# A second layer written anew at the end of a fused state-space kernel: centring by one matrix, norms folded, loads and statistics taken into the main loop

### What is the reference?

```python
xn = _layernorm(x)
x = x + L0_attn(xn) + L0_ffn(xn)          # 8 groups of Mamba heads, a gated FFN of 1792
xn = _layernorm(x)
x = x + L1_attn(xn) + xn @ (W * mask).T   # the "linear" product, 512 x 512

def L1_attn(x):
    h = x @ Win.T + bin                    # 512 -> DIM = 64
    for p in range(DEPTH):                 # DEPTH = 4, one after the other
        y = silu(layernorm(h, l1w, l1b))
        y = sconv(y)                       # complex decay: in the kernel cos/sin rows and scans
        h = h + y * scl
        y = layernorm(h, l2w, l2b)
        y = silu(y @ w1.T + b1)            # 64 -> 256
        h = h + y @ w2.T + b2
    return layernorm(h, lnlw, lnlb) @ Wout.T + bout
```

### What was edited?

- The second layer's weights are loaded in the last pass of the loop (`load_tail`), and the mask's product, the first four tiles' statistics and their norms move into the loop's last pass or its end. The last out product is in two halves with the square sums between them.
- The norm multiplies by a centring matrix (identity minus mean) instead of the mean matrix, ScalarE squares straight out of PSUM, and the affine of a norm is folded: into the bias and scale of the two activations, into `w1` and `b1`, into `wout` and an output bias that GpSimd adds.
- cos and sin rows are one [2, 256] operand; GpSimd's two products in a depth are on VectorE. Loops over depths are unrolled, and copies of a depth's weights and rows fall away.
- The linear product of a depth is in the first norm and the convolution only; the FFN of a depth reads PSUM twice (tanh and biased value), over four pairs of banks.
- In the loop, one `scores` and two `add_out` of VectorE stand elsewhere in the pass. Ahead of the loop, the second half of the transposes and dt's chain stand in other FFN steps, and a gate product is earlier.

```diff
+            def load_tail(t):
+
+                sp.wait_ge(S["x_done"], XT * (PAIRS - 1) + t)
+                if t == 4:
+                    sp.dma_start(lin_w[:], lin_wT.rearrange("(k p) n -> p k n", p=128)).then_inc(S["lin_loaded"], 16)
+                elif t == 5:
+                    sp.dma_start(lin_mask[:], lin_maskT.rearrange("(k p) n -> p k n", p=128)).then_inc(S["lin_loaded"], 16)
+                    for dst, src in ((w1_all[:], w1T), (w2_all[:], w2T), (wout[:], wout_T), (bout_row, bout)):
+                        sp.dma_start(dst, src).then_inc(S["w_loaded"], 16)
+                else:
+                    for dst, src in ((win[:], win_T.rearrange("(k p) n -> p k n", p=128)), (cmat[:], mean_mat)):
+                        sp.dma_start(dst, src).then_inc(S["w_loaded"], 16)
...
-            for dst, src in ((lin_w[:], lin_wT.rearrange("(k p) n -> p k n", p=128)), (trig[:], trig_d),
-                             (lin_mask[:], lin_maskT.rearrange("(k p) n -> p k n", p=128)),
-                             (win[:], win_T.rearrange("(k p) n -> p k n", p=128)), (mean_w[:], mean_mat),
-                             (w1_all[:], w1T), (w2_all[:], w2T), (wout[:], wout_T), (bout_row, bout)):
-                sp.dma_start(dst, src).then_inc(S["l1_loaded"], 16)
-            for j in range(TT):
-                sp.wait_ge(S["out_ready"], j + 1)
+            sp.dma_start(trig[:], trig_d).then_inc(S["trig_loaded"], 16)
+            for i, j in enumerate(OUT_TILES):
+                sp.wait_ge(S["out_ready"], i + 1)
...
-            for c in (CT - 2, CT - 1):
-                add_squares(PAIRS - 1, c)
-                split_o(PAIRS - 1, c)
+            add_squares(PAIRS - 1, CT - 2)
+            split_o(PAIRS - 1, CT - 2)
+            split_o(PAIRS - 1, CT - 1)
+            add_squares(PAIRS - 1, CT - 1)
             power(PAIRS - 1)
...
-            with pool.Fori(0, DEPTH) as l:
+            for l in range(DEPTH):
                 power(2 * l)
-                pool.wait_ge(S["row_ready"], l + 1)
-                for s in range(2):
-                    pool.wait_ge(S["z_done"], 2 * l + s + 1)
-                    nc.gpsimd.tensor_tensor(hxq[:, s, :], hv[:, s, :], row[:, 1, :], ALU.mult).then_inc(S["xq_done"], 1)
-                for s in range(2):
-                    pool.wait_ge(S["vr_done"], 2 * l + s + 1)
-                    nc.gpsimd.tensor_tensor(hvr[:, s, :], hvr[:, s, :], row[:, 1, :], ALU.mult).then_inc(S["y2_done"], 1)
                 power(2 * l + 1)
+                if l == 0:
+                    pool.wait_ge(S["bt_ready"], 1)
+                for j in (2 * l, 2 * l + 1):
+                    pool.wait_ge(S["lin_added"], j + 1)
+                    nc.gpsimd.tensor_tensor(total[:, j, :], total[:, j, :], bias_o[:], ALU.add).then_inc(S["bias_added"], 1)
             power(2 * DEPTH)
...
+            def half_silu(l):
+
+                for s in range(2):
+                    act.wait_ge(S["n_done"], 4 * l + s + 1)
+                    nc.scalar.activation(htz[:, s, :], hn[:, s, :], ACT.Tanh, scale=lhalf[:, l, 0:1], bias=lhalf[:, l, 1:2]).then_inc(S["tz_done"], 1)
+                    nc.scalar.activation(hv[:, s, :], hn[:, s, :], ACT.Identity, scale=lpar_all[:, l, 0:1], bias=lpar_all[:, l, 1:2]).then_inc(S["v_done"], 1)
+
+            def hidden_tanh(l, s, f):
+
+                i = 4 * l + 2 * s + f
+                if f == 0:
+                    act.wait_ge(S["up_done"], i + 1)
+                else:
+                    act.wait_ge(S["fv_done"], 2 * l + s + 1)
+                up = PS[:, UP[s][f]:UP[s][f] + 2, 0:SEQ]
+                nc.scalar.activation(halves(fft[:, s, f, :]), up, ACT.Tanh, scale=0.5, bias=b1p[:, 1, 2 * l + f:2 * l + f + 1]).then_inc(S["ht_done"], 1)
+                if f == 0:
+                    nc.scalar.activation(halves(ffv[:, s, f, :]), up, ACT.Identity, bias=b1p[:, 0, 2 * l + f:2 * l + f + 1]).then_inc(S["hv_done"], 1)
...
-                        tap(d, q, 1)
-                        if after_first:
-                            add_out(o, e, 2)
-                        tap(d, q, 2)
-                        if after_first:
-                            add_out(o, e, 3)
-                        tap(d, q, 3)
+                        for n in (1, 2, 3):
+                            tap(d, q, n)
                         gate(d, c)
...
                         scores(d, c - 1, 0)
+                        if c == 2:
+                            scores(d, c - 1, 1)
                         tap(d, q, 1)
                         low_y(d, c - 2)
                         tap(d, q, 2)
-                        scores(d, c - 1, 1)
+                        if c > 2:
+                            scores(d, c - 1, 1)
                         tap(d, q, 3)
                         gate(d, c)
                     silu(d, q)
+                    if last and q in (5, 6):
+                        if q == 5:
+                            dve.wait_ge(S["o_added"], 4 * d)
+                        tile_statistics(2 * q - 10)
+                        tile_statistics(2 * q - 9)
+                    elif last and q in (7, 8):
+                        if q == 7:
+                            statistics(0, 4)
+                            dve.wait_ge(S["lin_loaded"], 32)
+                        else:
+                            dve.wait_ge(S["w_loaded"], 96)
+                            nc.vector.tensor_tensor(cmat[:], ident[:], cmat[:], ALU.subtract).then_inc(S["cmat_ready"], 1)
+                        ks = slice(2 * q - 14, 2 * q - 12)
+                        nc.vector.tensor_tensor(lin_w[:, ks], lin_w[:, ks], lin_mask[:, ks], ALU.mult).then_inc(S["l1_masked"], 1)
+                    if c == 2 and after_first:
+                        add_out(o, e, 2)
+                        add_out(o, e, 3)
...
+            def normalize2(j):
+                if j >= 4:
+                    dve.wait_ge(S["ln2T_done"], j - 3)
+                if j % 2 == 0:
+                    dve.wait_ge(S["rstd1_ready"], (1, 1, 2, 3)[j // 2])
+                nc.vector.tensor_scalar(xn2_t[j % 4], total[:, j, :], mean_var[:, j, 0:1], norm_s[:, 1, j:j + 1], ALU.subtract, ALU.mult).then_inc(S["xn2_made"], 1)
+
             y_sum(e, CT - 2)
             gated(e, CT - 2)
             scores(e, CT - 1, 0)
             scores(e, CT - 1, 1)
             low_y(e, CT - 2)
-            dve.wait_ge(S["o_added"], 4 * e)
-            tile_statistics(0, TT // 2, S["bn2_done"])
             y_sum(e, CT - 1)
             gated(e, CT - 1)
+            normalize2(0)
+            normalize2(1)
             low_y(e, CT - 1)
-            dve.wait_ge(S["l1_loaded"], 144)
-            nc.vector.tensor_tensor(lin_w[:], lin_w[:], lin_mask[:], ALU.mult).then_inc(S["l1_masked"], 1)
+            normalize2(2)
+            normalize2(3)
             mean_square(e)
-            for j in range(4):
+            for j in range(3):
                 add_out(1, e, j)
-
-            dve.wait_ge(S["o_added"], 4 * PAIRS)
-            statistics(S["bn2_done"], S["aggr2_done"], S["var2_ready"], first=TT // 2)
-            dve.wait_ge(S["rstd1_ready"], 1)
...
+                dve.wait_ge(S["o_added"], 4 * e + j + 1)
+                tile_statistics(4 + j)
+                if j == 1:
+                    statistics(4, 6)
+            normalize2(4)
+            normalize2(5)
+            add_out(1, e, 3)
+            dve.wait_ge(S["o_added"], 4 * e + 4)
+            tile_statistics(7)
+            statistics(6, 8)
...
+            normalize2(6)
+            normalize2(7)
             for s in range(2):
                 dve.wait_ge(S["h0_done"], s + 1)
-                nc.vector.tensor_scalar(hs[:, s, :], PS[:, 4 + s, 0:SEQ], blp[:, 0:1], None, ALU.add).then_inc(S["h0_ready"], 1)
...
-            def affine(n, w, b):
-                for s in range(2):
-                    dve.wait_ge(S["yn_done"], 2 * n + s + 1)
-                    nc.vector.tensor_scalar(hv[:, s, :], hv[:, s, :], w, b, ALU.mult, ALU.add).then_inc(S["v_done"], 1)
+                    nc.vector.tensor_tensor(hn[:, s, :], hn[:, s, :], PS[:, 2 + s, 0:SEQ], ALU.mult).then_inc(S["n_done"], 1)
...
+            def hidden(l, s, f):
+
+                dve.wait_ge(S["ht_done"], 4 * l + 2 * s + f + 1)
+                if f == 0:
+                    dve.wait_ge(S["hv_done"], 2 * l + s + 1)
+                else:
+                    dve.wait_ge(S["fv_done"], 2 * l + s + 1)
+                nc.vector.scalar_tensor_tensor(out=ffh[:, s, f, :], in0=fft[:, s, f, :], scalar=1.0, in1=ffv[:, s, f, :], op0=ALU.add, op1=ALU.mult).then_inc(S["hh_done"], 1)
+
+            def hidden_biased(l, s):
+                dve.wait_ge(S["up_done"], 4 * l + 2 * s + 2)
+                nc.vector.tensor_scalar(halves(ffv[:, s, 1, :]), PS[:, UP[s][1]:UP[s][1] + 2, 0:SEQ], b1p[:, 0, 2 * l + 1:2 * l + 2], None, ALU.add).then_inc(S["fv_done"], 1)
...
                 norm(2 * l)
-                affine(2 * l, lpar[:, 0:1], lpar[:, 1:2])
-
```

(168 more changed lines are left out.)

373 lines of the change are left out of this document (171 added, 202 removed).

### Where does the old version spend its time?

One profiled execution on the slowest core, in us unless ns is written; L12 is line 12 of the kernel. 1 busy time (PEld: TensorE's weight loads), 2 busy tenths in 40 slices (PEclk: granted clock), 3 DMA queues, 4 the chain that ended last, 5 costly groups with the idle time before them and its releaser, 6 DMA issues.

```text
span 1921.0 us, 26936 instructions
## 1 busy us (share of the span) xinstructions
PE 1831.7 (95%) x9444; PEld 1407.7 (73%) x9444; DVE 1360.1 (71%) x1909; ACT 1163.5 (61%) x2394; POOL 771.3 (40%) x694
## 2 busy tenths in 40 slices
PE   7999999999999999999999999999999999995877
PEld 5767877778777777777777777777777777774343
DVE  6565447687778777876877687768777877774655
ACT  3434347676758676766676667667676867662231
POOL 4511233355236433633463356245534643232211
PEclk9999999999999999999999999999999999997888
DMA  4223442444234333423442444234323533222001
GB/s 135 89 82 115 143 142 88 127 128 136 83 121 144 104 105 129 146 88 114 136 149 75 122 138 147 67 127 141 123 83 121 157 97 98 88 77 81 1 0 44
DMA packets 172640, 205.95 MB, mean 107 GB/s; under 512 B 11617, under 2 KB 116449, under 8 KB 172386
## 3 DMA queue, kind: packets, MB, share of 16 engines
q1 hardware_dynamic: 172514, 204.32, 33.7%
HBM read 200.35 MB, written 3.93 MB: 106 GB/s over the span
## 4 chain that ended last, share of the span: by engine, by line
PE 74%; DVE 11%; issue 7%; ACT 4%; POOL 2%; DMA 1%; SPq 1%; POOLq 0%; DVEq 0%; ACTq 0%
PE PS L1260 21%; PE PS L1316 17%; PE PS L1270 14%; PE PS L1303 8%; PE PS L1231 6%; DVE acc L957 4%; PE PS L1242 3%; PE PS L1281 2%; DVE total L1002 2%; ACT acc L623 1%; DVE E L972 1%; POOL small L356 1%; POOL lstat L512 1%; DVE yn_lo L991 1%; PE PS L1291 1%
## 5 line engine op out<-in xcount | busy, mean ns | idle before, releaser
L957 DVE SCALAR_TENSOR_TENSOR acc<-PS,par_all,acc 128x510 f32<-128x510 f32 (+2 forms) x480 | 356.1, 742 | 206.5 <-ACT acc L623 204.6
L643 ACT ACTIVATE E<-csb,bias_t 128x256 f32<-128x256 f32 (+1 forms) x1024 | 381.1, 448 | 91.0 <-PE PS L1303 88.7
L325 POOL TENSOR_TENSOR wo_lo<-wo_raw,wo_hi 128x512 fp32r<-128x512 f32 x128 | 164.3, 1284 | 500.7 <-ACT wo_hi L667 500.7
L972 DVE TENSOR_TENSOR E<-E,cbm 128x768 f32<-128x768 f32 x256 | 297.0, 1165 | 0.0
L1260 PE MATMUL PS<-xn_hi,wx_hi 128*128 128x512 f32 x640 | 266.2, 416 | 5.2 <-DVE acc L957 5.2
L1260 PE MATMUL PS<-xn_lo,wx_hi 128*128 128x512 f32 x640 | 251.2, 393 | 0.0
L1260 PE MATMUL PS<-xn_hi,wx_lo 128*128 128x512 f32 x640 | 250.6, 392 | 0.0
L343 POOL TENSOR_TENSOR sqsum<-sqsum,sq 128x512 f32<-128x512 f32 x112 | 147.5, 1317 | 178.5 <-ACT sq L662 178.5
L1270 PE MATMUL PS<-xn_hi,wg_hi 128*128 128x512 f32 x512 | 210.3, 411 | 0.0
L1303 PE MATMUL PS<-E,xT 128*64 128x256 f32 (+1 forms) x2048 | 199.3, 334 | 8.1 <-DVE E L972 7.2
L1316 PE MATMUL PS<-wo_hi,yn_hi 128*128 128x512 f32 x512 | 203.3, 397 | 3.1 <-POOL wo_lo L325 3.1
(11 more groups left out here) (169 smaller groups left out, 3388.3 us busy)
## 6 DMA issues: line engine op xcount, KB each, us to landing
csb<-cs_rows SPq DMA_DIRECT2D x128, 768.0 KB, 5.1
wo_raw<-out_wT_in SPq DMA_DIRECT2D x128, 256.0 KB, 2.7
wx_raw<-in_wT_in SPq DMA_DIRECT2D x80, 256.0 KB, 2.9
wg_raw<-in_wT_in SPq DMA_DIRECT2D x64, 256.0 KB, 2.9
xb_raw<-gate_wT_in SPq DMA_DIRECT2D x28, 256.0 KB, 3.0
xb_raw<-up_wT_in SPq DMA_DIRECT2D x28, 256.0 KB, 3.3
dw_raw<-down_wT_in SPq DMA_DIRECT2D x28, 256.0 KB, 2.6
out<-total SPq DMA_DIRECT2D x8, 256.0 KB, 2.1
```

The costliest lines, as they stand in the source:

```text
L325: nc.gpsimd.tensor_tensor(lo, value, hi.bitcast(F32), ALU.subtract).then_inc(done, 1)
L643: a = nc.scalar.activation(E[:, c % 2, b, h, ROWS[s]], csb[:, c % 2, h, b, ROWS[s]], ACT.Exp, bias=bias_t[:, 4 * (d % 2) + 2 * b + s, GH * ...
L957: nc.vector.scalar_tensor_tensor(out=dst, in0=by_batch(PS[:, BX, :])[:, :, 0:SEQ - k], scalar=tap_par(d, t, 3 - k), in1=dst, op0=ALU.mult, ...
L972: nc.vector.tensor_tensor(E[:, c % 2, b], E[:, c % 2, b], m, ALU.mult).then_inc(S["sc_done"], 1)
```

### How long did it take before?

| what | us |
|---|---|
| time, median of 3 runs (1923.14 to 1924.36) | 1923.43 |
| time of the profiled execution | 1922.79 |
| its span | 1921.0 |
| TensorE busy in the span | 1831.7 (95%) |
| VectorE / ScalarE / GpSimd busy | 1360.1 / 1163.5 / 771.3 |
| FFN and what lies ahead of the loop | about 0 to 285 |
| loop of 16 passes | about 285 to 1743 |
| end of the last out product to the first mean of the second layer | 1743 to 1770.8 |
| four depths | 1770.8 to 1901.0 |
| last norm, output products, stores | 1901.0 to 1921.0 |

### What happened to the run time?

Change in run time: -3.0%.

The kernel after takes 1864.8 us (median, 1862.39 to 1866.79) against 1923.29 us of the kernel before in the same runs: a ratio of 0.9697, 95% interval 0.9681 to 0.9712, 58.5 us less. The profiled execution of after has a span of 1865.0 us, against 1921.0.

A forecast was written before the change was run, and what follows sets the result against it. TensorE sets the time until about 1743 us, then a chain of small dependent operations. The terms, 15 + 22 + 2 + 5 + 4 - 3 = 45 us less, gave 1878 us, with an 8-in-10 range of 1860 to 1893.

The forecast's parts named there:

- the second layer's part: Loop's end to output: 15 us less before the first mean matrix, 22 in four depths, 2 in last norm and output.
- The loads, the mask's product and half of the tiles' norms go ahead: Between loop and second layer: output additions begin near 1741.5, about 14 us to the first mean matrix; 15 us less together.
- Four depths, 22 us less.: Second layer's depths, about 32.5 us each: links removed and better FFN overlap save 5 to 6 us a depth, 22 in all.
- the subtraction that the centring matrix saves: In both norms of a depth: the subtraction ahead of the square falls away, 0.4 us each.
- Last norm and output, 2 us.: After the four depths: the last norm and output give 2 us.
- 3 us against, for GpSimd's additions and a low clock.: Set against the savings: 3 us for GpSimd's additions and a low clock in the second layer.
- The order in the passes: In the loop: the within-chunk products' wait for VectorE, 7.2 us, should shrink by 4.
- TensorE's idle time at 280 to 300 us shrinks by 3: Ahead of the loop: 5 us of TensorE's idle time at 280 to 300 shrink by 3.
- dt's respread: Ahead of the loop: spreading dt's chain over other FFN steps saves about 2 us.

### Why was the prediction right in direction and range, and short in size?

Forecast were 1878 us, 45 us less, with a range of 1860 to 1893. Measured were 1864.8, 58.5 less.

**The main cause: a shorter dependent chain in the second layer.** With the end of the loop, the second layer and the output taken over alone, the kernel took 1877.7 us, 44.6 of the 58.5 us less. With the new order of VectorE in the passes alone it took 1908.8, 13.5 less. Together that is 58.1, so what was changed ahead of the loop gave next to nothing. The forecast had 39 for the second layer's part and set 3 against it, and its main mechanism, that each link taken out of the chain counts, held. What it said of the parts:

- *The loads, the mask's product and half of the tiles' norms go ahead, 15 us less between the loop and the first depth.* Right: 16.1. The output additions started 4.4 us after the end of the last pass's square sums (the eight one-column products of a pass) before (1743.9 to 1748.25) and 1.5 us after it now (1729.1 to 1730.6), and from the first addition to the first centring are 14.3 us, where 22.6 were and 14 was expected. Another 5.0 us lie in the last pass itself, ahead of those sums. With the second layer's part alone the additions began at 1741.3, where 1741.5 was expected.
- *Four depths, 22 us less.* 24.8. Most of it is in the second norm (8.4 to 5.8 us in the last depth) and the FFN (8.2 to 6.5). Two runs price the parts: the linear product put back inside the second norm lengthened the four depths by 17.3 us, a pass of VectorE put behind each norm by 11.6. Neither puts the old kernel back exactly, and their sum is more than the 24.8 that was saved, so they are no shares of it. The terms that the forecast listed add up to 4.9 to 5.4 us a depth, a little less than the 5 to 6 that it counted, and 6.2 were measured. It had nothing for the scale and shift behind the first norm, which VectorE no longer does: from that norm to the second centring the last depth took 7.8 us instead of 9.1, which fits the 1.2 that a pass put back behind a first norm cost. One term was wrong: the subtraction that the centring matrix saves was to give 0.4 us in either norm. The first norm gave nothing (5.8 us before, 6.0 after), because a part of the linear product now stands on TensorE in front of the variances. With that product moved behind the norm, it took 5.3 us and the depths 100.6 instead of 105.4.
- *Last norm and output, 2 us.* Mis-sized: 5.3. The chain lost 2.2 us (centring to first output product 6.9 before, 4.7 after), and the output products themselves took 5.4 us instead of 9.5, at a mean granted clock of 0.69 instead of 0.50 and 0.65 in their two halves, and over six banks instead of four; how much each of these gave was not tried.
- *3 us against, for GpSimd's additions and a low clock.* Nothing of that came. VectorE's multiplications beside GpSimd's additions kept their 0.42 us, and TensorE's mean granted clock in the depths was 0.85 after and 0.84 before.

**The order in the passes: mis-sized.** The forecast took the waits of the within-chunk products (7.2 us) as the most that could be won and counted 4. With the new order alone the kernel took 1908.8 us, 13.5 less, and the loop itself was 11 us shorter. One group in each of the 16 passes had waited, for about 0.3 or 0.6 us by the rows; from the start of the group to the start of the next product the loss was 0.56 or 0.82. The Trainium skill warns of this in "Trainium Kernel Development and Optimization", section Performance Expectations: matmul busy time is a bad metric for the distance from the roofline, as matmuls are pipelined. The trace agrees: TensorE counted as busy for 99.5% of the loop before (1392.4 of 1400 us), and yet 0.8% more products fit into such a stretch with the new order.

**Ahead of the loop: the step that failed.** *TensorE's idle time at 280 to 300 us shrinks by 3, dt's respread gives 2.* The FFN did become shorter: the first x projection starts at 266.7 us instead of 271.3, and at 264.0 to 264.7 in three other kernels with the same code up to there; which of the moves gave it was not tried apart. But the gate product that was to fill the gap stands in TensorE's order with a wait of its own, 6.3 us for the one bank of gate products: VectorE emptied it at 284.2 us, behind a tanh of ScalarE (283.6) that stood behind exponentials, which waited for GpSimd's mask and a load. When it came, it ran at a granted clock of 0.50 for its first 3.5 us. Everything behind it is late; the first square sums came 1.4 us later than before, and 0.7 to 1.5 us earlier in the three other kernels. With that gate product back at its old place they came at 378.4 us, 5.8 earlier than in the kernel before, and the kernel took 1858.2 us. So dt's respread and the rest of the FFN gave more than the 2 us forecast, the gap of TensorE did not shrink, and the early gate product took nearly all of the gain back.

**The clock.** TensorE's granted clock was 0.71 from 1730 to 1765 us before, with an idle time of 13.6 us in it, and 1.00 from 1715 to 1745 after, where its longest wait was 1.25 us ahead of the output products and it is busy for 26 of 30 us; no term of the forecast had that, and how much of the time it gave was not tried. Rows of the kernel before:

```profile
1738.60 0.76 PE L1316 MATMUL PS<-wo_hi,yn_hi 128*128 128x512 f32 x1 [2.84 <-POOL wo_lo L325]
1739.16 0.63 PE L1316 MATMUL PS<-wo_lo,yn_hi 128*128 128x512 f32 x1
1739.58 0.63 PE L1316 MATMUL PS<-wo_hi,yn_lo 128*128 128x512 f32 x1
...
1742.22 0.40 PE L1316 MATMUL PS<-wo_hi,yn_hi 128*128 128x512 f32 x1
1742.45 0.40 PE L1316 MATMUL PS<-wo_lo,yn_hi 128*128 128x512 f32 x1
...
1757.46 5.51 PE L1398 MATMUL PS<-ident,xn_t 128*128 128x128 f32 x24 [13.60 <-DVE xn_t L1098]
```

The Trainium skill says in "TensorE: Matmul & The Clock Gate", section What's actually happening, that the clock has two states, half rate at 1.2 GHz and full rate at 2.4, and that activity lifts it. The trace agrees as far as it goes: steps of 0.42 to 0.43 us from product to product at 1739 us before, at a granted clock of 0.50 and behind an idle time of 2.84, and of 0.23 later in the same output products, at 1.00.

### What carries over to other kernels?

In a chain of small dependent steps, count every link and look at what stands ahead of it in the order of its engine: filling work that looks free by its busy time lengthens the chain if it stands between two links (17.3 us over four depths here), and cost nothing where the engine waited anyway. Price a wait from start to start of the groups around it, not by the idle time of the row. Before a product is moved forward to fill a gap, look for the slowest thing that it waits for, since it holds up all that stands behind it.

### What did the runs show of the hardware that was not expected?

The same small product took nearly twice as long at the lower of TensorE's two clocks as at the higher, and the idle time ahead of it does not settle alone which one it gets. The second centring of a depth (four instructions of 256 columns) took 2.07 us with 6.38 us of idle time ahead of it, in each of three depths of the kernel with the second linear product put back inside the second norm. It took 1.13, at a granted clock of 1.00, in two depths of the kernel with the first linear product moved wholly behind the first norm, with 1.23 us of idle time behind 7.1 us of linear products. With 2.95 us of idle time it took 2.07 twice, at a granted clock of 0.50, and 1.76 once in the kernel after, but 1.13 in one depth of the kernel with the gate product put back:

```profile
1808.53 1.13 PE L1524 MATMUL PS<-hs,cmat 128*128 128x256 f32 x4 [2.95 <-DVE hs L1255]
```

In the third depth the second norm behind it took 6.1 us in the slow case of the kernel after and 5.1 in the fast one of the kernel with the moved linear product, with the same instructions: a product that fills a long wait can be worth its time by the clock.
